# Retention half sums of six batches moved from VectorE to GpSimd, in a fused decoder block

## The edit

For the batches 3, 4, 7, 8, 11 and 12 the half sum of `prod` is issued by POOL behind its outer product of the batch two further on, and no longer by DVE right behind its products. The waits follow: DVE's next products, and PE's `reduced`, wait on a semaphore of POOL for those batches. The other ten half sums stay on DVE.

```diff
+        pool_sums = (3, 4, 7, 8, 11, 12)
+
+        def parts_done(eng, n):
+
+            if n in pool_sums:
+                eng.wait_ge(s["pool_part"], sum(m <= n for m in pool_sums))
+            else:
+                eng.wait_ge(s["part_ready"], n + 1 - sum(m <= n for m in pool_sums))
...
+            def part_sum(n):
+
+                gp.wait_ge(s["prod_ready"], 2 * n + 2)
+                due(gp, s["ret_psum"], n - 1)
+                gp.tensor_tensor(part[:, n % 2], prod[:, 0:XE // 2, :], prod[:, XE // 2:XE, :], ALU.add)\
+                    .then_inc(s["pool_part"], 1)
+
             gp.wait_ge(s["w1_loaded"], W1)
             for n in range(B):
                 g, b = n // QUAD, n % QUAD
                 outer_product(n)
+                if n - 2 in pool_sums:
+                    part_sum(n - 2)
...
             def query_products(n):
 
                 queries = qk[:, n % QUAD, 0, :].rearrange("p (h r) -> p r h", r=XE)
-                due(ve, s["part_ready"], n)
+                if n >= 1:
+                    parts_done(ve, n - 1)
...
-                ve.wait_ge(s["prod_ready"], 2 * n + 2)
-                due(ve, s["ret_psum"], n - 1)
-                ve.tensor_tensor(part[:, n % 2], prod[:, 0:XE // 2, :], prod[:, XE // 2:XE, :], ALU.add)\
-                    .then_inc(s["part_ready"], 1)
+                if n not in pool_sums:
+                    ve.wait_ge(s["prod_ready"], 2 * n + 2)
+                    due(ve, s["ret_psum"], n - 1)
+                    ve.tensor_tensor(part[:, n % 2], prod[:, 0:XE // 2, :], prod[:, XE // 2:XE, :], ALU.add)\
+                        .then_inc(s["part_ready"], 1)
...
             def reduced(n):
 
                 g, b = n // QUAD, n % QUAD
-                pe.wait_ge(s["part_ready"], n + 1)
+                parts_done(pe, n)
```

More of the change, by code:

```diff
@@ L194, in bass_decoder_block @@
             ln2_var ln3_pow ln3_rstd ln_mv ln_stats ln_std mb_ready mb_t memset_done nm_ready
-            nmr_ready nwx_set o_kept o_psum outer_ready pad_set part_ready pr_abs pr_ready
+            nmr_ready nwx_set o_kept o_psum outer_ready pad_set part_ready pool_part pr_abs pr_ready
             prod_ready q_psum q_small qk_ready qk_t qs_ready ret_kept ret_psum rg_ready rotT_psum
```

## The computation

```python
q = jnp.einsum('bld,hde->bhle', query, W_Q)      # 16 heads of 8 channels
k = jnp.einsum('bld,hde->bhle', key, W_K)
v = jnp.einsum('bld,hde->bhle', value, W_V)
q, k = _xpos(q, downscale=False), _xpos(k, downscale=True)
sim = jnp.einsum('bhnd,bhsd->bhns', q, k) * _decay_mask(L, H)[None]   # causal, gamma_h ** (n - s)
ret = jnp.einsum('bhns,bhsd->bhnd', sim, v)
ret = (ret - mu) / jnp.sqrt(var + GN_EPS)        # per head
return ret * gate @ out_w.T + out_b              # gate = silu(query @ g_w.T + g_b)
```

## Baseline

| | |
|---|---|
| median of 3 runs | 284.15 us (283.37 to 284.89) |
| profiled execution, own time | 282.64 us |
| its span | 280.9 us |
| retention loop, in the span | about 136 to 214 us |
| busy, whole span | PE 217.1 us (77%), DVE 238.6 us (85%), POOL 173.8 us (62%), ACT 154.9 us (55%) |
| busy in 144 to 172 us (28.00 us) | PE 27.04, DVE 24.10, POOL 22.50 |
| busy in 172 to 184 us (12.00 us) | PE 7.11, DVE 11.69, POOL 7.10 |
| busy in 184 to 214 us (30.00 us) | PE 25.11, DVE 27.29, POOL 28.56 |

### One profiled run, no edit

How to read it: one execution, slowest core, us unless ns; L and a number is a source line. 1 busy time by engine, 2 the same in 40 slices (tenths; PEclk the granted TensorE clock), 3 DMA queues, 4 the chain that set the end, 5 groups by cost and what they waited for, 6 DMA issues and landing times.

```text
span 280.9 us, 4584 instructions
## 1 busy us (share of the span) xinstructions
PE 217.1 (77%) x1291; PEld 153.8 (55%) x1299; DVE 238.6 (85%) x598; ACT 154.9 (55%) x373; POOL 173.8 (62%) x232
## 2 busy tenths in 40 slices
PE   0587369887999999998839998499859587577472
PEld 0434135356999998988416764465636254344261
DVE  4588999888888999998877999989997897888953
ACT  1288677656454633544431446073148977689754
POOL 7031055576888888894699966489989359610110
PEclk9999859999999999999988999999999979799868
DMA  6591000000000000000000000000000000010011
GB/s 198 157 236 39 0 0 2 1 1 2 0 4 0 2 0 4 0 0 9 24 9 13 19 19 19 0 12 0 1 0 2 0 0 0 3 39 20 19 40 37
DMA packets 10864, 6.53 MB, mean 23 GB/s; under 512 B 2236, under 2 KB 10198, under 8 KB 10840
## 3 DMA queue, kind: packets, MB, share of 16 engines
q1 hardware_dynamic: 10840, 6.24, 8.0%
HBM read 5.19 MB, written 1.05 MB: 22 GB/s over the span
## 4 chain that ended last, share of the span: by engine, by line
PE 48%; DVE 24%; issue 11%; ACT 8%; POOL 5%; SPq 2%; DMA 1%; DVEq 0%; POOLq 0%; ACTq 0%
PE bank L1388 6%; PE bank L1318 5%; PE bank L1331 5%; PE bank L1274 4%; PE bank L1397 3%; PE bank L1229 3%; DVE zv L1068 3%; PE bank L1213 2%; DVE rotT L1126 2%; DVE hm L1135 2%; PE bank L1284 2%; DVE xn L786 1%; ACT kq L663 1%; PE bank L1449 1%; PE bank L1376 1%
## 5 line engine op out<-in xcount | busy, mean ns | idle before, releaser
L404 POOL TENSOR_TENSOR zv<-zv 128x512 f32<-128x512 f32 x32 | 40.3, 1282 | 7.7 <-DVE zv L965 4.2
L1388 PE MATMUL bank<-zv,upper 128*128 128x512 f32 x64 | 32.0, 622 | 5.3 <-POOL zv L404 5.2
L334 POOL TENSOR_TENSOR kq<-rotT,hb_col 64x1024 f32<-64x1024 f32 x16 | 30.3, 1895 | 4.4 <-DVE dcoef L1008 1.8
L993 DVE TENSOR_TENSOR kq<-bank,rotT 64x512 f32<-64x512 f32 x32 | 22.0, 686 | 2.9 <-PE bank L1274 2.4
L1068 DVE TENSOR_TENSOR zv<-bank,zv 128x512 f32<-128x512 f32 x32 | 20.7, 681 | 3.9 <-PE bank L1388 3.9
L565 ACT ACTIVATE dec<-bank 128x512 f32<-128x512 f32 x16 | 9.6, 597 | 25.1 <-PE bank L1286 25.1
L1397 PEld LDWEIGHTS bank<-ident,zv 128*128 128x128 f32 x128 | 17.1, 197 | 10.3 <-issue 6.3
L441 POOL TENSOR_SCALAR hdq<-hm,wsc 128x1 f32<-128x1 f32 x16 | 4.6, 287 | 28.5 <-DVE hm L1138 28.5
L315 POOL TENSOR_TENSOR rt<-bcn,feat 128x128 f32<-128x128 f32 x16 | 7.0, 440 | 22.5 <-ACT feat L517 14.0
L1388 PEld LDWEIGHTS bank<-zv,upper 128*128 128x128 f32 x64 | 11.9, 193 | 16.4 <-POOL zv L404 11.1
L617 ACT ACTIVATE zv<-bank 128x128 f32<-128x128 f32 x16 | 4.4, 274 | 29.1 <-issue 16.6
(11 more groups left out here) (249 smaller groups left out, 665.7 us busy)
## 6 DMA issues: line engine op xcount, KB each, us to landing
x<-in_x_dram SPq DMA_DIRECT2D x4, 256.0 KB, 3.7
hbs_row<-in_ctxT_dram SPq DMA_DIRECT2D x16, 64.0 KB, 2.0
out_dram<-xo SPq DMA_DIRECT2D x8, 128.0 KB, 1.8
w<-in_w_dram SPq DMA_DIRECT2D x2, 256.0 KB, 3.2
hb_row<-in_hb_row_dram SPq DMA_DIRECT2D x1, 260.0 KB
hbs_row<-in_hbs_row_dram SPq DMA_DIRECT2D x1, 260.0 KB
w_big<-in_w_big_dram SPq DMA_DIRECT2D x1, 256.0 KB
w_q<-in_w_q_dram SPq DMA_DIRECT2D x1, 256.0 KB, 3.2
```

Of the source, the lines that this page charges most:

```text
L334: gp.tensor_tensor(kq[rows, :, n % 2, :].rearrange("p (k h) s -> p k h s", k=2), rotT[rows, :, n, :].unsqueeze(2).broadcast_to([D - 2 * RO ...
L404: gp.tensor_tensor(outer[:, n % 2, half_, :].rearrange("p r (h e) -> p r h e", e=XE), keys[:, half_].unsqueeze(3).broadcast_to([128, XE // ...
L993: ve.tensor_tensor(kq[rows, i::2, n % 2, :].rearrange("p (k j) s -> p k j s", k=2), bank[0][side, :].rearrange("p (k j s) -> p k j s", k=2 ...
L1388: pe.matmul(bank[4 + 2 * (n % 2) + i][:, :], upper[:, :], half_.rearrange("p r d -> p (r d)"), start=True, stop=True).then_inc(s["csum_psu ...
```

## On the chip

The edit cost 0.92% of the run time.

The kernel with the change takes 286.11 us (285.86 to 288.64, five runs) beside 284.14 us for the kernel before (283.06 to 284.89, five runs). The ratio is 1.0092, with a 95% interval of 1.0057 to 1.0127: slower by 0.9%. The profiled execution took 285.9 us, with a span of 284.1 us against 280.9 us.

What follows compares the result with a forecast made beforehand. It took PE and DVE as the limit up to 172 us, DVE to 184 us, POOL to 214 us. The terms +1.5 - 2.5 + 2.3 - 0.85 = +0.45 us gave 284.6 us, between 281.8 and 287.0 us.

Steps and rivals of the forecast that it cites:

- An early loss of 0.9 us at the products of batch 4 and about 1.5 us at those of batch 5: Retention loop: products of batch 4 wait for POOL's sum of batch 3, 0.9 us lost; then DVE and PE about 1.5 us late.
- About 2.5 us won back at batches 7 and 8, to stand 1 us ahead: Batches 7 and 8: DVE has other work while POOL adds, wins back about 2.5 us and stands 1 us ahead.
- A half sum on POOL takes 1.13 us: POOL's six half sums: about 1.13 us each, like one half of an outer product (2.27 / 2), 6.8 us in all.
- From 184 us POOL sets the pace, and the two late sums count as 2.3 us in its chain, less 0.85 us of idle time: From 184 us: sums of batches 11 and 12 add 2.3 us to POOL's chain; its 0.85 us idle absorbs part.
- The tail passes the loss on: Behind the retention loop: the tail passes on the summed loss of +0.45 us.
- DVE's lost sums unblock POOL, and the early loss stays small: POOL's stretched outer products: about 0.45 us less each, early loss under 0.7 us; about 282.3 us; chance of over 0.5% faster 0.26.

## Review

### Why the prediction was only partly right

The prediction gave 284.6 us, in a range of 281.8 to 287.0 us, with a change within half a per cent as the likeliest case (0.42) and slower by more at 0.32. The kernel took 286.11 us, 0.9% slower (ratio 1.0092, interval 1.0057 to 1.0127). The range held; the likeliest case did not come, and the loss came by a path that the prediction doesn't have. That the time lies in the range is owed to its width more than to the mechanism.

**The main cause.** In PE's program the eight matmuls that reduce batch 12 stand ahead of the gate product and of the running sums of batch 14. With its half sum on POOL, behind a quantisation and the outer product of batch 14, the reduction began at 206.22 us, not at 201.85 us. PE stood idle for 4.32 us, and then ran the three steps in 5.42 us, not 3.63 us, at a granted clock of 0.69 of full, where it had 1.00 before. DVE's products of batch 14 started 4.50 us behind those of batch 13, where it was 2.04 us before, and the loss was passed on to the end. Two single edits show it: with the half sum of batch 12 back on DVE the kernel took 283.72 us (ratio 1.0001 to the kernel before, interval 0.9975 to 1.0028), and with all six on POOL but PE's reduction of batch 12 issued behind the running sums of batch 14 it took 284.52 us (ratio 1.001, interval 0.9983 to 1.0038).

**The share of the clock.** With extra matmuls in PE's idle time the reduction waited just as long, the clock stayed at 1.00, the three steps took 3.74 us, and the kernel took 285.19 us where, on the same chip, the change took 286.49 us and the kernel before 284.66 us. So 1.30 of 1.83 us came back. The products of batch 14 came 2.82 us behind those of batch 13. So of the 4.50 - 2.04 = 2.46 us between the two products, the low clock makes 4.50 - 2.82 = 1.7 us, and the late order about 0.8 us. This share is read from the one stretch: over the whole span the granted clock was no lower in eight runs of the change than in those of the kernel before on the same chip (0.937 to 0.948 and 0.935 to 0.948), as the clock falls at other places too. The Trainium skill, page "TensorE: Matmul & The Clock Gate", section "What's actually happening", says that the chip sets TensorE's clock by how busy the engine has been and that an idle one goes to 1.2 GHz. This trace agrees: 0.50 of full, the lower of the two levels, was granted from 208 to 210 us, behind the 4.32 us of idle time. The trace of the kernel before had shown the price of such a wait: behind 4.50 us of idle time ahead of the running sums of batch 1 they took 3.37 us, where they took 1.88 us at full clock.

**The sum of batch 12 alone is not enough.** Alone on POOL it made PE wait for 2.91 us, the clock stayed at 1.00, and the kernel took 284.67 us (ratio 1.0015, interval 0.9981 to 1.0049). The sum of batch 11 makes POOL later: with the two together the wait was 4.32 us and the clock 0.58 over the three steps. The length of the wait doesn't settle the clock by itself, though: a wait of 2.32 us for DVE at another place left it at 1.00 in the kernel before, and was followed by 0.50 from 180 to 182 us in the kernel with these two sums on POOL.

Point by point:

- *An early loss of 0.9 us at the products of batch 4 and about 1.5 us at those of batch 5*: right. They started 0.91 and 1.69 us later than before, each time with 1.15 us of waiting for POOL's sum. The second figure is more than the prediction's own numbers give (164.2 - 163.30 = 0.9 us), as they leave POOL's queue where it was; with the sum of batch 3 in it, that of batch 4 ended at 164.95 us.
- *About 2.5 us won back at batches 7 and 8, to stand 1 us ahead*: right in kind, but too large and too early. From the products of batch 7 to those of batch 9 the delay went from 1.63 to 0.70 us, 0.9 us won back. DVE stood ahead first at the products of batch 11, by 0.37 us, after batches 9 and 10, whose half sums it still made itself.
- *A half sum on POOL takes 1.13 us*: too low. The six took 1.26 to 1.72 us, 1.49 us on average, 8.9 us in all.
- *From 184 us POOL sets the pace, and the two late sums count as 2.3 us in its chain, less 0.85 us of idle time*: this step failed. POOL's last outer product did begin 1.22 us later (210.64 against 209.42 us), but 0.70 us of that was there at 184 us (the norm that opens this stretch began at 184.17, not at 183.47 us), so its chain grew by 0.5 us from there, not by 2.3 - 0.85 = 1.45 us. And the chain did not set the pace: that outer product was done at 212.91 us, and the running sums that need it began at 214.67 us, behind other work of PE. The prediction counted POOL's own queue there and left out the other reader of the half sum: PE waits for it in its program order, with work behind it that was ready, and comes out of the wait at a lower clock. The wait of 4.32 us and the 5.42 us behind it stand in no term of the sum, although the order of PE's program shows that such a wait can arise.
- *The tail passes the loss on*: right. In the two profiled executions DVE's last products ended 3.2 us later (217.28 against 214.09 us), and the span was 3.2 us longer. The medians lie 1.97 us apart.
- *DVE's lost sums unblock POOL, and the early loss stays small* (the way to a faster kernel): little of it came. POOL's outer products of batches 5 and 6 shrank from 2.72 and 2.71 to 2.27 us, but that of batch 8 grew from 2.27 to 2.73 us, and all sixteen took 39.8 us, 40.3 us before. The early loss didn't stay under 0.7 us. And with the five sums other than batch 12's on POOL the kernel was no faster than before (ratio 1.0001, interval 0.9975 to 1.0028). Taking work off DVE gave nothing by itself: DVE waited instead, 8.9 us ahead of its products in place of 3.9 us.

What stays open: with only the sums of batches 11 and 12 on POOL the kernel took 289.04 us, 2.55 us more than with all six on the same chip. The products of batches 13 and 14 were 5.41 us apart, which is 0.9 us of it, and those of batch 13 came 0.97 us later. The granted clock was lower ahead of them, 0.57 in place of 0.79 from 144 to 152 us and 0.86 in place of 1.00 from 176 to 188 us; why it fell there isn't explained.

### What to carry to other kernels

Before an operation goes to another engine, list everyone who waits for its result, and for each in-order engine among them what stands behind that wait: an engine that isn't the bottleneck can become one when it stands in front of work that is ready. Where a producer gets later, move the consumer's instruction later in its own queue too; here that one move brought the ratio from 1.0092 to 1.001. And look at the granted clock behind a TensorE wait, as the wait can cost more than its length: here the steps behind it ran at 0.69 and took 5.42 us, not 3.63 us.

### What was not expected of the hardware

DVE's add of rotated queries and keys, which reads two tensors from SBUF, took 3.18 us at 203.28 us, where it takes 0.42 us when nothing is in its way and took 0.66 us at most in the kernel before. It ended at 206.46 us, just behind three POOL operations in a row that ended at 206.16 us; so it didn't get in between them. The products beside it, which read PSUM and SBUF, took 0.67 to 0.69 us throughout. The Trainium skill, page "SBUF — State Buffer", section "Who interferes with whom", says that a DVE instruction with two SBUF inputs contends with a GpSimd instruction that reads SBUF, by a lock that one of them holds for its whole instruction. The trace agrees, and shows that the one who waits can lose more than one turn: 3.18 us, about the length of two and a half POOL operations. It cost little here, since DVE's next products waited for the last of the three anyway.
